# Scatters waited for once, a reordered gated update and a reordered expert prelude in a graph network kernel

### What does this kernel compute?

```python
# x: 3125 x 256; 50000 edges (src, dst), dst sorted
x = x + gat(layernorm(x), src, dst)          # attention over edges, 8 heads
x = x + slice_attention(layernorm(x))        # 8 heads, 64 slices
x = x + gru(layernorm(x), src, dst)          # messages summed by src, then:
    # r, z = sigmoid(gi + gh); n = tanh(i_n + r * h_n)
    # x_new = (1 - z) * n + z * x
    # return gamma * (x_new - mu) / sqrt(var + eps) + beta
x = x + experts(layernorm(x))                # top 2 of 8 experts:
    # logits = x @ Wg + bg + bias; w = softmax(top_k(logits, 2))
    # h = relu(x @ W1[e] + b1[e]); out = sum_k w_k * (h @ W2[e] + b2[e])
```

### Which lines change?

The scatters are dealt out anew: 174 in the front, none in gat_edges, 178 in slice_attention, 40 in message_tables (before: 182, 18, 164, 28). They share one semaphore that lives through these stages, and only message_tables waits for it. In the gated update VectorE runs the update of a tile last in each step instead of second, with larger lags for the steps behind it. In the expert stage the gate's weights are loaded one stage earlier; the stores of the normalized rows, the loads and casts of the second expert weights, and the subtraction of their low halves are interleaved tile by tile; rows are stored in the order p * 25 + i instead of i * 128 + p; and one of the two products of the list making goes to ScalarE.

```diff
-SENT_BY_SCORES, SENT_AHEAD, SENT_BEHIND, SENT_BY_SLICES, SENT_BY_MESSAGES = (
-    (0, 182), (182, 190), (190, 200), (200, 364), (364, EC))
+SENT_BY_SCORES, SENT_BY_SLICES, SENT_BY_MESSAGES = (0, 174), (174, 352), (352, EC)
...
-def send_edges(pool, sender, table, first, last):
-    issue_edges(pool, sender, table, first, last)
-    pool.wait_ge(sender.sent, 16 * (last - first))
...
 # front
-                send_edges(pool, sender, t["rec_src"], *SENT_BY_SCORES)
+                issue_edges(pool, sender, t["rec_src"], *SENT_BY_SCORES)
 # gat_edges
-                issue_edges(pool, sender, t["rec_src"], *SENT_AHEAD)
                 with pool.Fori(0, BODIES) as g:
...
-                issue_edges(pool, sender, t["rec_src"], *SENT_BEHIND)
-                pool.wait_ge(sender.sent, 16 * (SENT_BEHIND[1] - SENT_AHEAD[0]))
 # slice_attention
-                send_edges(pool, sender, t["rec_src"], *SENT_BY_SLICES)
+                issue_edges(pool, sender, t["rec_src"], *SENT_BY_SLICES)
 # message_tables
-                send_edges(pool, sender, t["rec_src"], *SENT_BY_MESSAGES)
+                issue_edges(pool, sender, t["rec_src"], *SENT_BY_MESSAGES)
+                pool.wait_ge(k.sent, 16 * EC)
 # gated_update
+                load_weights(k, sp, S["gate_loaded"], [
+                    (k.w_gate[:], chunks(t["w_gate"])), (k.gate_bias[:], across(t["b_gate"])),
+                    (k.gate_more[:], across(t["gate_bias"]))])
+                sp.wait_ge(S["gate_loaded"], 48)
...
-                staggered(dve, [(low_part, 1), (update, 2), (moments, 2), (refine, 3), (finish, 6)])
+                staggered(dve, [(low_part, 1), (moments, 3), (refine, 5), (finish, 8), (update, 2)])
...
-                staggered(act, [(prepare, 0), (copy_turned, 1), (root, 3), (gates, 2)])
+                staggered(act, [(prepare, 0), (copy_turned, 1), (root, 4), (gates, 2)])
 # experts, SyncE
-                load_weights(k, sp, S["gate_loaded"], [...])
-                for e in range(NE):
-                    sp.dma_start(w2_l[:, e].bitcast(F32), chunks(t["e_w2"][e])).then_inc(w2_loaded[e], 16)
...
+                for i in range(NT):
                     sp.wait_ge(S["normed"], i + 1)
-                    sp.dma_start(t["xn_rows"][bass.ts(i, P), :], xn[:, o, :]).then_inc(stored[o], 16)
+                    sp.dma_start(turned_rows(t["xn_rows"][:, :])[:, i, :], xn[:, i % 4, :]).then_inc(stored[i % 4], 16)
+                    if i % 2 and i // 2 < NE:
+                        e = i // 2
+                        sp.dma_start(w2_l[:, e].bitcast(F32), chunks(t["e_w2"][e])).then_inc(w2_loaded[e], 16)
...
-                        sp.dma_start(last_part[g][:, c], t["expert_rows"][c * NP + a:c * NP + a + TOK, :].rearrange(
-                            "(i p) d -> p i d", p=P)).then_inc(back[g], 16)
+                        sp.dma_start(last_part[g][:, c], turned_rows(t["expert_rows"][c * NP:(c + 1) * NP, :])[
+                            :, g * U:(g + 1) * U, :]).then_inc(back[g], 16)
 # experts, VectorE: all low halves (four stood behind the gate's rows, four behind the lists)
+                    e = (i - 9) // 2
+                    if i % 2 and 0 <= e < NE:
                         dve.wait_ge(S["w2_high"], e + 1)
                         nc.vector.tensor_tensor(w2_l[:, e], ..., ALU.subtract).then_inc(S["w2_low"], 1)
 # experts, VectorE: lists
-                    for v in range(2):
-                        last = nc.vector.tensor_tensor(
-                            moving[b % 2][:, :, v, :], high_hot,
-                            value[:, v, cols].unsqueeze(2).to_broadcast([P, B5, SLOT_TILES]), ALU.mult)
+                    nc.vector.tensor_tensor(
+                        moving[b % 2][:, :, 0, :], high_hot[b % 2],
+                        value[:, 0, cols].unsqueeze(2).to_broadcast([P, B5, SLOT_TILES]), ALU.mult).then_inc(S["list_made"], 1)
 # experts, ScalarE
-                for e in range(NE):
-                    act.wait_ge(w2_loaded[e], 16)
-                    nc.scalar.copy(w2_h[:, e], w2_l[:, e].bitcast(F32)).then_inc(S["w2_high"], 1)
-                staggered(act, [(keep_turned, 0)])
+                for i in range(NT):
+                    act.wait_ge(S["turned"], i + 1)
+                    if i >= 4:
+                        act.wait_ge(S["gated"], i - 3)
+                    nc.scalar.copy(xt[:, i % 4, :, :], ...).then_inc(S["turned_copied"], 1)
+                    e = (i - 5) // 2
+                    if i % 2 and 0 <= e < NE:
+                        act.wait_ge(w2_loaded[e], 16)
+                        nc.scalar.copy(w2_h[:, e], w2_l[:, e].bitcast(F32)).then_inc(S["w2_high"], 1)
...
+                for b in range(2 * NT // B5):
+                    act.wait_ge(S["high_made"], b + 1)
+                    if b >= 2:
+                        act.wait_ge(S["list_used"], b - 1)
+                    for n in range(B5):
+                        last = nc.scalar.activation(moving[b % 2][:, n, 1, :], high_hot[b % 2][:, n, :], ACT.Copy,
+                                                    scale=value[:, 1, b * B5 + n:b * B5 + n + 1])
+                    last.then_inc(S["weights_made"], 1)
```

More of the change, by code:

```diff
@@ L152, with __init__ @@
 class Sender:
-    def __init__(self, k, sem):
+    def __init__(self, k, sem, sent):
         self.k = k
-        self.scattering, self.sent = sem("scattering"), sem("sent")
-def send_edges(pool, sender, table, first, last):
-    issue_edges(pool, sender, table, first, last)
-    pool.wait_ge(sender.sent, 16 * (last - first))
+        self.scattering, self.sent = sem("scattering"), sent
 def issue_edges(pool, sender, table, first, last):
@@ L311, in sort_pass @@
         counts, total, before = sb("counts", [P, P]), sb("total", [P, P]), sb("before", [P, P])
-        sender = Sender(k, sem)
+        sender = Sender(k, sem, sem("sent"))
         dve_step, source_set, counted, summed, placed, tallied, scanned, scattered, reloaded = (
@@ L378, in _ @@
                 pool.wait_ge(counted, 2)
-                send_edges(pool, sender, t["rec_sort"], 0, EC)
+                issue_edges(pool, sender, t["rec_sort"], 0, EC)
+                pool.wait_ge(sender.sent, 16 * EC)
                 pool.sem_inc(scattered, 1)
@@ L456, in front @@
         chosen = first_space[:, EC * RW:EC * RW + 2 * PICK * WIDE].rearrange("p (s n h a) -> p s n h a", s=2, n=PICK, h=H1)
-        sender = Sender(k, sem)
+        sender = Sender(k, sem, k.sent)
         hot = hot_scans.rearrange("p (s q c) -> p s q c", s=2, q=LEVEL)
@@ L1961, in gated_update @@
         rz, new = sb("rz", [P, 2, 2 * D]), sb("new", [P, 2, D])
-        names = ("loaded", "zeroed", "dve_step", "ready", "halved", "beta_added", "normed", "turned",
+        names = ("loaded", "gate_loaded", "zeroed", "dve_step", "ready", "halved", "beta_added", "normed", "turned",
                  "turned_copied", "product", "gates", "candidate", "tanh_done", "chain", "tile_var", "tile_sqrt",
@@ L2209, in experts, with turned_rows @@
     B5 = 5
-    TOK = U * P
+    def turned_rows(table):
+        return table.rearrange("(p i) d -> p i d", i=NT)
     with ctx:
@@ L2215, in experts @@
         b1, b2 = sb("b1", [P, NE * EK]), sb("b2", [P, NE * D])
-        w_gate, b_gate, g_bias = sb("w_gate", [P, KC, NE]), sb("b_gate", [P, NE]), sb("g_bias", [P, NE])
         rank, cap, iota_h = sb("rank", [P, NE]), sb("cap", [P, SLOT_TILES]), sb("iota_h", [P, SLOT_TILES])
@@ L2239, in experts @@
         low_hot = spare[:, 0:HOTS].rearrange("p (b n c) -> p b n c", b=2, n=B5)
-        high_hot = spare[:, HOTS:HOTS + HIGHS].rearrange("p (n c) -> p n c", n=B5)
+        high_hot = [spare[:, HOTS + b * HIGHS:HOTS + (b + 1) * HIGHS].rearrange("p (n c) -> p n c", n=B5) for b in range(2)]
         who_f = spare[:, 0:EG * NE].rearrange("p (g e) -> p g e", e=NE)
@@ L2248, in experts @@
         cum = logit[:].rearrange("p i e -> p (i e)").rearrange("p (e i) -> p e i", e=NE)
-        names = ("gate_loaded", "w1_loaded", "filled", "dve_step", "stats_ready", "sqrt_ready", "normed", "turned",
-                 "turned_copied", "gated", "gap", "gap_exp", "chosen", "ranked", "listed", "list_made", "list_used",
+        names = ("w1_loaded", "filled", "dve_step", "stats_ready", "sqrt_ready", "normed", "turned",
+                 "turned_copied", "gated", "gap", "gap_exp", "chosen", "ranked", "listed", "list_made", "high_made", "weights_made", "list_used",
                  "lists_ready", "experts_known", "w2_high", "w2_low", "rows_turned", "x_high", "x_low", "w1_high", "w1_low",
@@ L2266, in _ @@
             def _(sp):
-                load_weights(k, sp, S["gate_loaded"], [
-                    (w_gate[:], chunks(t["w_gate"])), (b_gate[:], across(t["b_gate"])), (g_bias[:], across(t["gate_bias"]))])
-                for e in range(NE):
-                    sp.dma_start(w2_l[:, e].bitcast(F32), chunks(t["e_w2"][e])).then_inc(w2_loaded[e], 16)
                 sp.wait_ge(S["filled"], 1)
                 for c in range(2):
```

(70 more changed lines are left out.)

### What did one profiled run look like?

How to read it: one execution, slowest core, us unless ns; L and a number is a source line. 1 busy time by engine, 2 the same in 40 slices (tenths; PEclk the granted TensorE clock), 3 DMA queues, 4 the chain that set the end, 5 groups by cost and what they waited for, 6 DMA issues and landing times. The chain is left out here.

```text
span 2311.4 us, 42995 instructions
## 1 busy us (share of the span) xinstructions
PE 1798.5 (78%) x10548; PEld 1399.2 (61%) x10549; DVE 1633.9 (71%) x3702; ACT 656.0 (28%) x1314; POOL 1417.8 (61%) x1430
## 2 busy tenths in 40 slices
PE   4978815888898894498886988888887898449993
PEld 2557714666666663366744866666665666439993
DVE  6969984888888885875555877777774666486774
ACT  4410001222122220242012433333333443317761
POOL 1977775777777776777545777777773110017771
PEclk8979956888888886698888999999998989569996
DMA  3122204444444444000023444444433000422225
GB/s 116 37 66 81 64 24 106 113 112 113 112 112 112 113 112 82 6 1 1 1 87 84 104 106 105 105 105 106 105 105 48 0 0 0 135 105 81 86 87 192
DMA packets 218851, 186.76 MB, mean 81 GB/s; under 512 B 153103, under 2 KB 183059, under 8 KB 218520
## 3 DMA queue, kind: packets, MB, share of 16 engines
q0 software_dynamic: 58624, 126.32, 20.0%
q1 hardware_dynamic: 157010, 56.36, 9.9%
q10 hardware_dynamic: 3142, 3.20, 0.4%
HBM read 160.03 MB, written 25.70 MB: 80 GB/s over the span
## 5 line engine op out<-in xcount | busy, mean ns | idle before, releaser
L173 POOL DMA_INDIRECT tab_rec_src<-edge_rec,pos_i x392 | 406.4, 1037 | 164.9 <-issue 123.4
L1737 POOL DMA_INDIRECT p_rows<-tab_msg_rows,p_rec x416 | 397.2, 955 | 159.2 <-issue 159.2
L981 POOL DMA_INDIRECT p_rows<-tab_gat_rows,p_rec x416 | 393.3, 946 | 126.7 <-issue 126.4
L1162 PE MATMUL banks<-p_msg,p_hot 128*128 128x264 f32 x832 | 301.6, 504 | 6.5 <-DVE large L1048 6.3
L1909 PE MATMUL banks<-large,p_hot_t 128*128 x832 | 208.9, 395 | 79.1 <-DVE p_msg L1792 78.2
L1162 PEld LDWEIGHTS banks<-p_msg,p_hot 128*128 128x128 f32 x832 | 176.6, 242 | 93.5 <-DVE large L1048 62.8
L1909 PEld LDWEIGHTS banks<-large,p_hot_t 128*128 128x128 f32 x832 | 152.7, 192 | 132.5 <-issue 114.8
L1792 DVE TENSOR_TENSOR p_msg<-banks,p_rows 128x512 f32<-128x512 f32 x208 | 141.8, 688 | 121.8 <-DMA p_rows<-tab_msg_rows,p_rec 110.2
L1919 PE MATMUL banks<-p_msg,p_hot 128*128 128x257 f32 x832 | 199.7, 382 | 3.3 <-ACT p_msg L1860 3.3
L1048 DVE TENSOR_TENSOR large<-large,banks 128x264 f32 x416 | 177.4, 426 | 30.1 <-PE banks L1162 2.4
L1037 DVE TENSOR_TENSOR p_msg<-p_rows,banks 128x512 f32<-128x512 f32 x208 | 142.1, 683 | 74.6 <-DMA p_rows<-tab_gat_rows,p_rec 74.4
(11 more groups left out here) (519 smaller groups left out, 3884.0 us busy)
## 6 DMA issues: line engine op xcount, KB each, us to landing
p_low<-tab_low_rows SPq DMA_DIRECT2D x14, 896.0 KB
p_rec<-tab_rec_gat SPq DMA_DIRECT2D x416, 9.0 KB
p_rows<-tab_gat_rows,p_rec POOLq DMA_INDIRECT x416, 2.8
p_rec<-tab_rec_src SPq DMA_DIRECT2D x416, 1.0 KB
p_rows<-tab_msg_rows,p_rec POOLq DMA_INDIRECT x416, 2.8
tab_rec_src<-edge_rec,pos_i POOLq DMA_INDIRECT x392
p_w_l<-in_e_w SPq DMA_DIRECT2D x8, 512.0 KB, 7.4
p_w<-in_e_w SPq DMA_DIRECT2D x8, 512.0 KB
```

The costliest lines, as they stand in the source:

```text
L173: nc.gpsimd.indirect_dma_start(table[0:EP, :], bass.IndirectOffsetOnAxis(ap=k.pos_i[:, c:c + 1], axis=0), k.edge_rec[:, 2 * c:2 * c + 2], ...
L981: nc.gpsimd.indirect_dma_start(rows[:, s, :], None, t["gat_rows"][:, :], bass.IndirectOffsetOnAxis(ap=rec[:, s, 0:1], axis=0)).then_inc(ro ...
L1162: nc.tensor.matmul(k.ps[:, PRODUCTS + n, 0:W], hot[:, c * BATCH + n, :], msg[:, c, n, :], start=True, stop=True).then_inc(multiplied, 1)
L1737: nc.gpsimd.indirect_dma_start(rows[:, s, :], None, t["msg_rows"][:, :], bass.IndirectOffsetOnAxis(ap=rec[:, s, 0:1], axis=0)).then_inc(ro ...
```

### How long did it take before?

| | us |
|---|---|
| time, median of three (2306.16 to 2315.26) | 2310.89 |
| profiled execution, its own time | 2313.13 |
| profiled execution, span | 2311.4 |
| TensorE busy | 1798.5 (78%) |
| VectorE busy | 1633.9 (71%) |
| GpSimd busy | 1417.8 (61%) |
| ScalarE busy | 656.0 (28%) |
| 392 scatters (line 173), busy | 406.4 |

### Did it help?

The kernel now needs 2.4% less time.

The changed kernel takes 2255.56 us (median of four runs, 2252.03 to 2258.61) against 2310.76 us before; the ratio is 0.9761, with a 95% interval of 0.9736 to 0.9785. That is 55.2 us, or 2.4%. The profiled execution took 2254.73 us, its span 2253.0 us.

The account below looks back on a forecast made before the run. The prediction took GpSimd's unpaused gathers and scatters, and in-order engines' waits on each other in the last two stages, as bounds. Scatters 19, gated update 10, expert prelude 9, lists 4, tail 3: 2311 - 45 = 2266 us, range 2246 to 2286.

Parts of the forecast that it names:

- Scatters: Front and edge stage: ends without waits for scatters and an earlier first gather were to save 19 us in sum.
- without the final wait: End of the edge stage: GpSimd sat 9.71 us after its last scatter; without that wait the stage ends 8 us sooner.
- the same step for the front: End of the front: 7 us of GpSimd's 13.85 us wait saved, as its last store still has to land.
- the eight scatters ahead of the first gather: Edge stage's start: the first gather stood behind eight scatters of 1.26 us; 4 us more saved.
- the scatters moved to later stages: Slice and message stages: 14 and 12 added scatters, 1.26 us each, fit into GpSimd's idle ends there.
- Gated update: Gated update: TensorE waited 13.5 us for low halves; the update behind the moments fills VectorE's wait for the gates: 10 us.
- Expert prelude: Expert stage's start: ScalarE's eight casts of 1.04 us kept the first copy until 1995.67; 9 of 12 us taken.
- The rival: Expert prelude: interleaved weight loads hold ScalarE, VectorE and TensorE 7.4 us each; 59 us lost, 2334 us; slower: chance 0.02.
- List making: Expert stage's lists: one of two products of 0.44 us leaves VectorE in ten batches, saving 4 us.
- Tail: Kernel's tail: loads come in longer runs; VectorE waited 0.81 us per group for them; 3 us saved.

### Why was the prediction right, and where a step of it was wrong?

The forecast was 2266 us in a range of 2246 to 2286, and 2255.56 us was measured: the direction and the range were right, and the gain came out at 55.2 us instead of 45. The main cause of the measured outcome is that three independent parts each took a wait off the path. Put into the old kernel alone, the scatters' part saved 15.6 us, the gated update's order 17.8 us, and the expert stage without its new list making 18.6 us; together 52.0 of the 55.2 us, and the rest is within the intervals. That the forecast came as near as it did is partly luck: the gated update and the expert stage's start gave 11 us more than forecast and the expert groups 4.8 that it did not have, while the list making gave none of its 4 and the scatters 3 less than their 19.

**Scatters: 15.6 us for the 19 forecast, and the reason failed.** The forecast took 19 us, 8 of them because the edge stage would end sooner "without the final wait". With all scatters left in place and only the waits taken out, the kernel gained 4.4 us in place of the 15 that this step and the same step for the front (7 us) imply, and the next stage still began 8.35 us after GpSimd's last scatter, with no instruction of the stage waiting for it. With the scatters also dealt out anew, the edge stage ended 1.6 us after its last arithmetic and lost 12.9 us, the front 7.7 us (in the changed kernel). The 8 us are saved, but by having no scatters at a stage's end, not by not waiting for them. The step that took 4 us for the eight scatters ahead of the first gather held: it came 5.3 us after the stage's start instead of 10.8. The fault was to read a stretch of idle time with a semaphore wait in it as the price of that wait. What in a stage's end waits for GpSimd's scatters, the runs don't show. The Trainium skill, page "DMA: Bandwidth & Descriptors", section "Anatomy of one DMA — SWDGE (gpsimd) path", puts the fixed cost of a DMA issued by GpSimd at about 2.0 us, most of it completion; no run here measures a lone scatter, and the 8.35 us at the stage's end are four times that.

The step that the scatters moved to later stages fit into GpSimd's idle ends held for message_tables (64.4 us with 12 scatters more against 63.1, and 63.0 in a second kernel with them) and failed for slice_attention. GpSimd had been idle for 18.8 to 27.1 us at that stage's end, and 14 scatters of 1.26 us fit into this; but the stage did not end before 6.3 us after the last of them, in both kernels with the new shares. So VectorE, idle for 1.43 us there in all six kernels with the old shares, was idle for 3.80 us in the changed kernel and for 6.00 us with the scatters' part alone, a cost of 2.4 and 4.6 us. The whole stage's time hides it, 247.3 us against 249.1, because the clock of this stage differs by the execution. A few scatters fewer there would save it; no run tried that.

**Gated update: the mechanism was right but only half of it, and the term was mis-sized: 10 us forecast, 17.8 measured.** The forecast read TensorE's 13.5 us of waiting for low halves (what is left of a value when its rounded high part is subtracted, which VectorE computes) and gave it to the place of the update in VectorE's list. Moving the update last, with ScalarE's square root where it was, took TensorE's wait for the low halves from 13.4 to 3.4 us and the kernel by 7.8 us. The other half was ScalarE's: its square root of four tiles stood ahead of the gates of the next tile and waited 23.4 us in all for the variances. With the root one step later as well, that wait fell to 2.6 us and the stage from 200.8 to 192.2 us. The forecast never looked at ScalarE's waits. Neither half was to be had by longer lags alone: with those and the update in its old place the kernel took 2307.95 us, ratio 0.9995, and ScalarE still waited 19.3 us. So the new place brought 7.8 us, and the root's step some 10 on top of it and nothing without it. Each square root also needs two table loads, of 1283 ns each in these traces. The Trainium skill, page "ScalarE: Activation LUTs", section "What ACT_TABLE_LOAD costs", has the same 1283 ns, and a further 1380 ns of drain per switch; the trace of the kernel before shows the square root ending at 1960.35 us, the load at 1960.36 and the sigmoid behind it at 1961.66, so no drain on either side of it here.

Part of the term was clock, which the forecast left out. The stage's 800 matmuls were busy for 172.85 us at a mean granted clock of 0.89 before, 166.01 us at 0.91 with the update moved, and 163.48 us at 0.94 in the changed kernel (162.74 us, again at 0.94, with the whole reordering alone). Before, the granted clock was between 0.83 and 0.99 in seven of the stage's first nine stretches of 20 us, and TensorE was busy for 16.9 to 19.0 us in these; after, it stayed at 1.00, the level of 2.4 GHz, from 1767 to 1907 us. The clock alone doesn't make the stage's time: at the same 0.91 the stage took 211.1 us with the old order and 200.8 with the update moved.

**Expert prelude: 12.2 us for 9, and the cause was read from one of two holds.** The forecast said that eight casts of 1.04 us kept ScalarE from its first copy until 1995.67 us, took 9 of these 12 us, and held back 3 for SyncE's interleaved loads. (The copy is of a turned tile, which TensorE's gate product reads.) From the stage's start to the logits it was 46.7 us before and 34.6 us after. Two things were missing from the forecast's reading. The casts took 8.3 us; the other 7.0 us of ScalarE's time up to that copy were waits for the eight weight loads, one before each cast. And the first store of a row tile, issued behind the same loads, kept VectorE from the fifth tile for 12.07 us, until 1995.36 us. The two holds ended within 0.3 us of each other, so moving the casts alone could have let only the four tiles through that were already normalized: some 5 us by the later pace of 1.2 us a tile, an estimate. The change took both away at once, and no run separates them; what they have in common is the eight loads ahead of everything else in SyncE's list. The interleaved loads cost next to nothing that reached TensorE: VectorE waited up to 2.89 us for stores to land, but TensorE turned and gated a tile every 1.2 us with one gap of 0.26 us, at a granted clock of 0.50, the level of 1.2 GHz. The rival, in which each of the eight loads held ScalarE for its full landing, did not come: the loads were issued four tiles ahead of their casts.

**List making: wrong, 4 us forecast and nothing gained.** The step was that VectorE's list is the bound and gets 0.44 us shorter in each of ten batches. It got shorter, but the stretch took 24.2 us, as before (24.1), and 23.9 us with both products on VectorE in the otherwise new stage. A batch's round trip now sets the pace, as VectorE waits for TensorE in each batch. VectorE's comparisons end 1.3 us into a batch, ScalarE's five scalings take 1.30, TensorE's ten matmuls 1.35 and the handing over the rest of some 4.2 us, and with two buffers that is 2.1 us a batch, where VectorE alone had needed 2.19.

**Tail: right, 2.7 to 2.8 us for 3.** VectorE's wait for the rows read back in longer runs fell from 0.8 us to 0.2 or less in most groups, and it now works nearly without a pause at 3.0 us a group.

**Not in the forecast: 4.8 us in the expert groups.** The first group begins 1.3 us sooner behind the lists, where four subtractions of low halves (4.63 us of VectorE) stood before, and the 32 groups take 197.8 us instead of 201.3. The cause of the second is open; see below.

### What carries over to other kernels?

Before a wait at a stage's end is given a price, ask what else holds that end; to move the work away from the end can be worth what taking the wait out is not, and the stage that takes the work in needs room for the same hold. When an engine stands idle at a stage's start, look for every engine whose wait ends at that moment, and for what their releasers have in common. In a pipeline of in-order engines look at the waits of every engine that stands in the loop, not only at the one that the bottleneck names: here half of the gain hung on one step more for ScalarE's square root, and it was to be had only together with VectorE's new order. When an operation moves from the busiest engine to another inside a double buffer, add up the round trip first; it replaces the old bound if it exceeds two of the old periods, and nothing is gained if it comes near them.

### What did the runs show of the hardware?

A stage that issued scatters from GpSimd nearly up to its end handed over to the next stage only 6.3 to 8.4 us after the last of them, even where the stage has no wait for them (6.7 and 8.35 us at two stage ends with the waits alone taken out, 6.3 us at the end of slice_attention in the two kernels with the new shares); where none was issued in the last microseconds of the stage, the next one began 1.6 us after the last arithmetic. The cause of the hold was not tried.

TensorE's matmuls came at two steady rates at the same granted clock of 1.00. Here is a window of 25 us from the groups of the kernel before and one of after:

```profile
2125.00:2150.00 25.00, 25.00 (x217) 25.00 (x216) 18.06 (x31) 17.17 (x29) 20.02 (x17) 1.00 0.28 89
```

```profile
2073.00:2098.00 25.00, 25.00 (x223) 25.00 (x222) 18.81 (x33) 17.77 (x30) 19.82 (x18) 1.00 0.28 87
```

That is 25 us over 217 or 115 ns a matmul against 112, with TensorE busy all the time in both. Both kernels with the new expert stage ran at 222 to 223 in nearly all such windows, and the old expert stage ran at 217 to 218 in all six kernels that have it. The matmuls themselves are the same in both. The two versions differ in the place of tiles in SBUF, in the code around the loop and in the order of the rows in HBM; which of these it is was not tried.

The same code can differ between executions by more than some of the terms here: slice_attention, unchanged, took 249.1 us in the profile of before at a mean granted clock of 0.83, 245.4 us at 0.85, and 241.3 us at 0.87 in two others. A term of a few microseconds is read from timed rounds, or from the same stretch in several profiles.
